# AdaLN block with a gated scan and a mixture of experts: the attention half scheduled as a deeper software pipeline, with a direct Silu gate and more row buffers

### What does this kernel compute?

```python
sa, ca, ga, sb, cb, gb = (silu(c) @ wmod) split in six; |ga|, |gb| raised to 0.25 at least
h = layernorm(x) * (1 + ca) + sa                      # x: 2 x 2048 x 256
def attn(x):                                          # D = 256, F = 768
    xn = rmsnorm(x) * w_mix
    g, v, d = xn @ Wg.T + bg, xn @ Wv.T + bv, xn @ Wd.T + bd
    a = 0.001 + 0.998 * sigmoid(d)
    s[t] = a[t] * s[t-1] + sigmoid(g[t]) * tanh(v[t])  # scan over the 2048 tokens
    x = x + s
    xn = rmsnorm(x) * w_ffn
    return x + (silu(xn @ W_gate.T) * (xn @ W_up.T)) @ W_out.T
x = x + ga * attn(h)
h = layernorm(x) * (1 + cb) + sb
p = softmax(h @ router); the best 2 of 8 experts for each token
moe = sum over them of p_e * (gelu(h @ w1[e]) * (h @ v1[e])) @ w2[e] + bias   # F = 704
out = x + gb * moe
```

### What was edited?

The work is the same, in another order. TensorE does the last three of a block's twelve gate/up products one step later, each behind one of the first three projections of block r, and the transposes of the second norm come behind these. Both output products follow each other, between gate/up products. Each pair of transposes is taken apart. The router's ranks move one step later. The loop of two turns over steps 3 and 4 is written out.

ScalarE makes the gate with Silu, and VectorE multiplies it with the up product once; the sigmoids of the projections are made from a tanh of half the argument (VectorE's 0.998, 0.001 become 0.499, 0.5; one more ScalarE pass of 128x512 makes the sigmoid of g). The last low part of hidden goes from VectorE to GpSimd, the low parts of the gate/up and output weights from GpSimd to VectorE. x_again has two buffers, the second norm its own xn2_sb, and the store of x_again is issued by SyncE. At the start the modulation weights come in two pieces, in another order of loads, and the statistics and the centring of a block's first norm are done up to three steps ahead. At the end, expert 0's w1/v1/w2 are split right behind the last output product, and GpSimd's w2 splits come behind its last scatter.

Core of the diff (the lists of the steps before are in the kernel above; only their new form is shown, with removed lines left out as "..."):

```diff
+RING_STEP = [
+    ("gvd", 0, 0), ("gu", -2, 9), ("gvd", 0, 1), ("gu", -2, 10), ("gvd", 0, 2), ("gu", -2, 11), ("gvd", 0, 3), ("gvd", 0, 4),
+    ("gvd", 0, 5), ("gu", -1, 0), ("gu", -1, 1), ("out", -2, 0), ("out", -2, 1), ("gu", -1, 2), ("gu", -1, 3), ("gu", -1, 4),
+    ("gu", -1, 5), ("gu", -1, 6), ("gu", -1, 7), ("gu", -1, 8),
+]
+TP_STEP = [("xn2", -1, 0), ("xn2", -1, 1), ("h2", -3, 0), ("h2", -3, 1), ("state", 0, 0), ("state", 0, 1), ("xn", 1, 0), ("xn", 1, 1)]
...
-        x_again = at("x_again", [P, TPB, D], F32)
+        x_again = at("x_again", [P, 2, TPB, D], F32)
...
+        xn2_sb = at("xn2_sb", [P, TPB, D], F32)
...
-        gg_sb = at("gg_sb", [P, 2, BLK], F32)
...
-        def body(step, stages):
-
-            for r in range(-1, 3):
-                step(r, None)
...
+            sp.dma_start(ct[:], cond_t).then_inc(cond_in, 16)
+            load_wmod(0, 0, BLK)
+            load_x(0)
+            sp.dma_start(vec[:], vecs).then_inc(vec_in, 16)
+            sp.dma_start(gvd_raw[:], gvd_t.rearrange("(k p) n -> p k n", p=P)).then_inc(raw_in[0], 16)
+            load_wmod(1, BLK, 6 * D)
+            sp.dma_start(cn[:], consts).then_inc(cn_in, 16)
+            load_x(1)
+            sp.dma_start(gu_raw[:], gu_t.rearrange("(k p) n -> p k n", p=P)).then_inc(raw_in[1], 16)
+            sp.dma_start(rw_sb[:], router).then_inc(consts_in, 16)
...
+            def step(r):
+                if on(r):
+                    gvd(r, 0)
+                if on(r - 2):
+                    gate_up(r - 2, 9)
+                if on(r):
+                    gvd(r, 1)
+                if on(r - 2):
+                    gate_up(r - 2, 10)
+                if on(r):
+                    gvd(r, 2)
+                if on(r - 2):
+                    gate_up(r - 2, 11)
+                if on(r - 1):
+                    xn2_transposes(r - 1, 0)
+                    xn2_transposes(r - 1, 1)
+                if on(r):
+                    gvd(r, 3)
+                    gvd(r, 4)
+                if on(r - 4):
+                    rank_tokens(r - 4)
+                if on(r - 3):
+                    h2_transposes(r - 3, 0)
+                    h2_transposes(r - 3, 1)
+                if on(r):
+                    gvd(r, 5)
+                if on(r - 1):
+                    gate_up(r - 1, 0)
+                    gate_up(r - 1, 1)
+                if on(r - 3):
+                    router_logits(r - 3)
+                if on(r - 2):
+                    ffn_out(r - 2, 0)
+                    ffn_out(r - 2, 1)
+                if on(r - 1):
+                    gate_up(r - 1, 2)
+                    gate_up(r - 1, 3)
+                    gate_up(r - 1, 4)
+                if on(r):
+                    state_transposes(r, 0)
+                    state_transposes(r, 1)
+                if on(r - 1):
+                    gate_up(r - 1, 5)
+                if on(r + 1):
+                    xn_transposes(r + 1, 0)
+                if on(r - 1):
+                    gate_up(r - 1, 6)
+                if on(r + 1):
+                    xn_transposes(r + 1, 1)
+                if on(r - 1):
+                    gate_up(r - 1, 7)
+                    gate_up(r - 1, 8)
+
+            pe.wait_ge(cond_rep, 1)
+            pe.wait_ge(wmod_in[0], 16)
+            modulation(0, 0)
+            modulation(1, 0)
+            pe.wait_ge(wmod_in[1], 16)
+            for b, n in [(0, 1), (1, 1), (0, 2), (1, 2)]:
+                modulation(b, n)
+            for r in range(-1, 12):
+                step(r)
...
+            def gvd_activation(q, n):
...
+                at_column = kind * KD + c
+                if kind == 1:
+                    act.activation(tv_sb[:, c, :], bank("gvd", q, n), ACT.Tanh,
+                                   bias=vec[:, V_BIAS + at_column:V_BIAS + at_column + 1]).then_inc(gvd_act, 1)
+                    act.wait_ge(gvd_act, q * 3 * KD + n)
+                    act.activation(sg_sb[:, c, :], sg_sb[:, c, :], ACT.Identity, bias=half[:, 0:1], scale=0.5).then_inc(sigmoid_r, 1)
+                else:
+                    act.activation((sg_sb, None, dec_sb)[kind][:, c, :], bank("gvd", q, n), ACT.Tanh,
+                                   bias=half_bias[:, at_column:at_column + 1], scale=0.5).then_inc(gvd_act, 1)
...
-            def gate_sigmoid(q, m):
-                act.wait_ge(gu_mm, q.v * 2 * KFA + 2 * m + 1)
-                if q.n >= 1 or m >= 2:
-                    act.wait_ge(gg_r, q.v * KFA + m - 1)
-                act.activation(sig_sb[:, m % 2, :], bank("gu", q, 2 * m), ACT.Sigmoid).then_inc(sig_r, 1)
...
+            def gate_silu(q, m):
+                act.wait_ge(gu_mm, q * 2 * KFA + 2 * m + 1)
+                if q >= 1 or m >= 2:
+                    act.wait_ge(hf_r, q * KFA + m - 1)
+                act.activation(sig_sb[:, m % 2, :], bank("gu", q, 2 * m), ACT.Silu).then_inc(sig_r, 1)
...
+            def step(r):
+                if on(r):
+                    gvd_activation(r, 0)
+                if r == 0:
+                    split_out()
+                if on(r - 1):
+                    xn2(r - 1)
+                if on(r - 2):
+                    hidden_hi(r - 2, 3)
+                if on(r):
+                    gvd_activation(r, 1)
+                if on(r - 1):
+                    xn2_hi(r - 1, 0)
+                    xn2_hi(r - 1, 1)
+                if on(r - 2):
+                    hidden_hi(r - 2, 4)
+                    gate_silu(r - 2, 5)
+                if on(r):
+                    gvd_activation(r, 2)
+                if on(r - 3):
+                    h2_copy(r - 3, 0)
+                    h2_copy(r - 3, 1)
+                if on(r - 2):
+                    hidden_hi(r - 2, 5)
+                if on(r):
+                    gvd_activation(r, 3)
+                    gvd_activation(r, 4)
+                    gvd_activation(r, 5)
+                if on(r - 1):
+                    gate_silu(r - 1, 0)
+                if on(r + 1):
+                    front(r + 1)
+                if on(r - 3):
+                    router_exp(r - 3)
+                if r == 9:
                     act.wait_ge(out_mm, NBLK * 2)
                     split_w13_hi(act, 0, 0)
                     split_w2_hi(act, 0, 0)
...
+                if on(r - 1):
+                    hidden_hi(r - 1, 0)
+                    gate_silu(r - 1, 1)
+                if on(r + 1):
+                    xn(r + 1)
                 if r == -1:
                     copy_rows()
...
+                if on(r - 1):
+                    hidden_hi(r - 1, 1)
+                if on(r + 1):
+                    xn_hi(r + 1, 0)
+                if on(r - 1):
+                    gate_silu(r - 1, 2)
+                if r == -2:
+                    split_gvd()
+                if on(r + 1):
+                    xn_hi(r + 1, 1)
+                if on(r):
+                    middle(r)
+                if on(r - 1):
+                    hidden_hi(r - 1, 2)
+                    gate_silu(r - 1, 3)
                 if r == -1:
...
+                    split_gu()
+                if on(r - 1):
+                    gate_silu(r - 1, 4)
+
+            split_gvd()
+            for r in range(-1, 11):
+                step(r)
+            split_w13_hi(act, 1, EXPW)
+            split_w2_hi(act, 1, EXPW)
...
             def hidden(q, m):
 
-                v.wait_ge(sig_r, q.v * KFA + m + 1)
-                v.tensor_tensor(gg_sb[:, m % 2, :], bank("gu", q, 2 * m), sig_sb[:, m % 2, :], ALU.mult).then_inc(gg_r, 1)
-                v.wait_ge(gu_mm, q.v * 2 * KFA + 2 * m + 2)
-                if q.n >= 1 or m >= 2:
-                    v.wait_ge(hid_l, q.v * KFA + max(m - 1, 0))
-                v.wait_ge(gg_r, q.v * KFA + m + 1)
-                v.tensor_tensor(hf_sb[:, m % 2, :], bank("gu", q, 2 * m + 1), gg_sb[:, m % 2, :], ALU.mult).then_inc(hf_r, 1)
+                v.wait_ge(sig_r, q * KFA + m + 1)
+                v.wait_ge(gu_mm, q * 2 * KFA + 2 * m + 2)
+                if q >= 1 or m >= 2:
+                    v.wait_ge(hid_l, q * KFA + m - 1)
+                v.tensor_tensor(hf_sb[:, m % 2, :], bank("gu", q, 2 * m + 1), sig_sb[:, m % 2, :], ALU.mult).then_inc(hf_r, 1)
 
...
+            def step(r):
+                if on(r - 3):
+                    softmax_start(r - 3)
+                if r == 10:
+                    split_w13_lo(v, 0, 0, pieces=[1])
+                if on(r - 1):
+                    hidden(r - 1, 0)
+                if on(r):
+                    scan(r, 1)
+                if on(r - 3):
+                    top2(r - 3)
+                if on(r - 2):
+                    add_ffn(r - 2, 0)
+                if on(r - 3):
+                    place_top2(r - 3)
+                if on(r):
+                    keep_last(r)
+                if on(r - 2):
+                    add_ffn(r - 2, 1)
+                if r == -2:
+                    first_rows(0)
+                if on(r - 2):
+                    gate_xo(r - 2)
```

(194 more changed lines are left out.)

653 lines of the change are left out of this document (226 added, 427 removed).

### What does the profiler show before the change?

The page is one execution under the profiler, slowest core; times in us unless marked ns, Lnnn a source line. Parts: engine busy times, 40 slices in busy tenths (PEclk is TensorE's granted clock), DMA queues, the critical chain, the costliest instruction groups (busy, mean ns, idle before and its releaser), DMA issues.

```text
span 955.0 us, 20303 instructions
## 1 busy us (share of the span) xinstructions
PE 837.5 (88%) x5017; PEld 744.2 (78%) x5018; DVE 622.6 (65%) x1688; ACT 363.2 (38%) x658; POOL 443.8 (46%) x438
## 2 busy tenths in 40 slices
PE   5558899988989989523999999999999999999994
PEld 2447888877878978522898998989989899899994
DVE  3775798878888677462556556565565756655653
ACT  2736465546455342221224224242242423322221
POOL 1434364756658566573234434344343434433333
PEclk9869999989999979755999999999999999999997
DMA  7000402202010220446122424325242121212221
GB/s 266 23 23 1 138 23 68 90 24 89 28 61 34 79 68 35 157 154 213 30 43 37 127 45 117 55 34 134 38 127 45 34 45 34 44 34 44 34 45 16
DMA packets 48928, 65.22 MB, mean 68 GB/s; under 512 B 4928, under 2 KB 43968, under 8 KB 48896
## 3 DMA queue, kind: packets, MB, share of 16 engines
q1 hardware_dynamic: 30704, 41.83, 14.9%
q0 software_dynamic: 13392, 18.27, 9.6%
q10 hardware_dynamic: 4800, 4.74, 1.5%
HBM read 41.28 MB, written 23.54 MB: 68 GB/s over the span
## 4 chain that ended last, share of the span: by engine, by line
PE 63%; POOL 9%; DVE 9%; issue 7%; ACT 6%; DMA 3%; ACTq 0%; DVEq 0%; SPq 0%; POOLq 0%
PE ps L1309 13%; PE ps L1311 13%; PE ps L1310 13%; PE ps L1342 5%; PE ps L454 4%; PE ps L455 4%; PE ps L456 4%; POOL routed L1169 3%; POOL hid_lo L369 3%; ACT squares L652 2%; PE ps L1318 2%; DMA out_rows<-y_moe,tok_moe 1%; DVE h_sb L884 1%; ACT xn_sb L668 1%; DVE stats L863 1%
## 5 line engine op out<-in xcount | busy, mean ns | idle before, releaser
L1309 PE MATMUL ps<-w_moe_hi,xT_moe_hi 128*128 x426 | 167.4, 393 | 1.3 <-DVE xT_moe_lo L1441 1.3
L1495 POOL TENSOR_TENSOR y_moe<-y_moe 128x256 f32<-128x256 f32 x71 | 51.8, 729 | 240.4 <-DVE y_moe L1459 240.4
L1311 PE MATMUL ps<-w_moe_lo,xT_moe_hi 128*128 x426 | 161.4, 379 | 0.0
L1310 PE MATMUL ps<-w_moe_hi,xT_moe_lo 128*128 x426 | 161.2, 378 | 0.0
L1501 POOL DMA_INDIRECT out_rows<-y_moe,tok_moe x71 | 111.0, 1564 | 33.2 <-issue 32.8
L1400 ACT ACTIVATE hidT_hi<-ps 128x768 fp32r<-128x768 f32 x71 | 57.7, 812 | 163.6 <-PE ps L1342 163.6
L1309 PE MATMUL ps<-w_moe_hi,hidT_hi 128*128 x355 | 106.6, 300 | 2.3 <-issue 2.3
L1394 ACT ACTIVATE gelu_moe<-ps 128x704 f32<-128x704 f32 x71 | 53.8, 758 | 133.8 <-PE ps L1311 133.8
L1311 PE MATMUL ps<-w_moe_lo,hidT_hi 128*128 x355 | 101.0, 284 | 0.0
L1310 PE MATMUL ps<-w_moe_hi,hidT_lo 128*128 x355 | 100.5, 283 | 0.0
L1459 DVE SCALAR_TENSOR_TENSOR y_moe<-ps,gate_moe,gates 128x256 f32<-128x256 f32 x142 | 62.1, 479 | 52.6 <-PE ps L1357 46.6
(11 more groups left out here) (197 smaller groups left out, 2035.1 us busy)
## 6 DMA issues: line engine op xcount, KB each, us to landing
raw<-in_w SPq DMA_DIRECT2D x8, 1408.0 KB
x_moe<-routed SPq DMA_DIRECT2D x74, 132.5 KB, 2.3
raw<-in_w SPq DMA_DIRECT2D x8, 640.0 KB
x_sb<-in_x SPq DMA_DIRECT2D x8, 512.0 KB, 4.4
x_again<-in_x SPq DMA_DIRECT2D x8, 512.0 KB, 3.7
out_rows<-x_again ACTq DMA_DIRECT2D x8, 512.0 KB
wmod_sb<-in_wmod SPq DMA_DIRECT2D x1, 1536.0 KB, 6.6
gu_raw<-in_gu_t SPq DMA_DIRECT2D x1, 1536.0 KB, 13.2
```

The costliest lines, as they stand in the source:

```text
L1309: pe.matmul(dst, a_hi, b_hi, start=first, stop=False)
L1310: pe.matmul(dst, a_lo, b_hi, start=False, stop=False)
L1311: return pe.matmul(dst, a_hi, b_lo, start=False, stop=last)
```

### How fast was the old version?

| what | value |
|---|---|
| median of 3 runs | 955.04 us (954.33 to 958.66) |
| the profiled execution's own time | 956.73 us |
| its span | 955.0 us |
| mean granted TensorE clock (share of 2.4 GHz) | 0.937 |
| TensorE busy over the span | 837.5 us (88%) |
| VectorE busy | 622.6 us (65%) |
| ScalarE busy | 363.2 us (38%) |
| GpSimd busy | 443.8 us (46%) |

### What was expected?

TensorE was taken to bound the first 447 us, with gaps left by other engines' ordering. Gains of 16 (middle), 9 (start) and 8 us (end) sum to 33 us, from 955 to 922 us, range 904 to 940.

### Faster or slower?

Change in run time: -3.9%.

The kernel after takes 919.09 us (median of four runs, 918.68 to 919.83) against 955.68 us before (954.33 to 958.66 in the same comparison): a ratio of 0.9614, 95% interval 0.9589 to 0.9638. The profiled execution took 918.68 us, its span is 916.9 us against 955.0.

What follows compares the result with a forecast made beforehand.

Steps and rivals of the forecast that it cites:

- The step for the middle: Middle of the attention half: less VectorE work and earlier xn make steps about 38.5 us, 2.3 us less in seven: 16 us.
- The step for the start: Start: the 7.1 us wait for second-norm rows gets covered, modulation and statistics come earlier; 9 us gained.
- The step for the end: End of the attention half: last residual, base row and splits move off the chain or ahead; 8 of some 12 us gained.
- The count of 0 for ScalarE: Attention half: an added ScalarE pass twice a block and possible table loads cost 0, ScalarE being busy 23 of 41 us.
- The way to the other side: Attention steps: ScalarE's and GpSimd's in-order lists hold a bank 2 us more a step, giving about 962 us; slower: 0.05.

### Why was the prediction right in its sum, and which of its steps were wrong?

The forecast was 922 us, the kernel takes 919.1 us. The sum was right while its terms were not: it held 16 us for the middle of the attention half, 9 us for the start, 8 us for the end, and the spans show 24.4, 23.4 and minus 12.6 us, with 2.9 us more from the expert half. That they add up to so near the forecast is luck.

**The main cause** of the gain is that TensorE waits less in the attention half. In the middle it stood idle 19.3 of 321.6 us before and 4.5 of 297.2 us after, at a granted clock of 0.99 in place of 0.95: 14.8 us less idle, and 9.6 us less busy for the same products. Two parts of the change make this together: the gate by Silu with one multiplication on VectorE, and the new lists, which are the orders in which the engines take their work. With the gate by Sigmoid and two multiplications put back into the new lists the middle took 321.5 us, as long as before (time 942.9 us). With Silu put into the old lists it took 311.0 us (time 943.2 us), and with the sigmoids of the projections also made from a tanh it took 307.4 us (time 944.1 us). All together take 297.2 us, so in the middle the new lists gain nothing without the gate, the gate gains 11 to 14 us without the new lists, and the two together 24 us. The rest of the gain is the start, 23.4 us. In times: the gate is worth about 12 to 13 us in the old lists and 24 us in the new ones. The new lists bring the first norm's rows before TensorE asks for them: the wait fell from 18.8 to 1.5 us, while with Silu in the old lists 15.8 us of it stayed. The gate keeps TensorE from waiting for its banks, the five PSUM buffers that its products go to: with the old gate in the new lists it waited 8.5 us in four times for the bank that VectorE's first multiplication frees. Whether that is because VectorE has less to do, or because ScalarE frees this bank now, no run parts.

**The step for the middle**: it said that VectorE has little slack, that 0.69 us times six come off it and that the first norm's rows come early, which turns steps of 40 to 41 us into steps of 38.5, 2.3 us less in each of seven. That both parts matter was right, and so, nearly, was the step after: cut at the first projection of each block, it takes 38.9 us on average, with no idle time of TensorE left and a granted clock of 1.00. The step before was misread. It was taken from windows cut at round times, which hold fewer products than a step; cut at the same events, the steps took 40.8, 44.9, 42.5 and 43.7 us, with a granted clock of 0.92 in the second. So a step became 4.1 us shorter and not 2.3: in four steps TensorE lost 11.2 us of idle time and 5.0 us of busy time, at a granted clock of 1.00 in place of 0.97, and the second of these stood in no term of the forecast. These four steps hold 16.2 of the 24.4 us; 8.0 us lie ahead of them, and what is behind them takes as long as before (91.4 and 91.5 us). Deferring the last three gate/up products has its share: without that, and with the sixth Silu moved to fit, the kernel took 929.8 us, 10.7 us more. Without that fit it took 940.0 us, since the Silu, late in ScalarE's list, held a bank for 14.7 us in six waits.

**The step for the start** was mis-sized: 9 us said, 23.4 us found. The first projection came 8.0 us earlier, as the modulation and statistics promised. The fill behind it, from there to the first gate/up product, shrank by another 15.4 us. Of the forecast's reasons one was there: the first three projections of the next block now run while the second norm's rows are made, which covers the wait of 7.1 us. The other was missed: the second scan of the first block took 7.57 us before, beside GpSimd's 6.85 us split of the gate/up weights, and takes 1.28 us after, when that split is VectorE's. TensorE stood behind that scan, and from the first projection to the state transposes it is now 13.2 us in place of 21.3. These reasons are read from the traces; no run undid the start. That it has nothing to do with the gate is shown by the run with the old gate, which kept the start's gain (22.6 and 29.3 us).

**The step for the end failed, in sign too.** It said that the residual, the base row (the bias added to the residual, to which the experts' results go) and the splits of expert weights come off the critical chain or ahead, and that 8 of 12 us are won. In fact the passage from the last output product to the first expert product grew by 12.6 us (48.8 to 61.4 us). The residual no longer waits for scatters and ScalarE's splits are off the chain; the base row is still on it, with 2.4 us in place of 4.8. But the forecast looked at what left the chain and not at who waits for the thing that was put last. GpSimd's split of expert 0's w2 went behind all scatters; SyncE waits for it, 23.9 us, to reload the buffer, and the pad rows stand behind that in SyncE's list. Before, SyncE waited for it too, 19.4 us, but it was done before the pads could go. With only this split put ahead of the last scatters, the passage was 51.5 us and the kernel took 909.2 us, 9.9 us less than after.

Even then the passage is 2.7 us longer than before, so the 8 us of relief do not show at all. No run was made on this; the traces show where they went. From the end of the residual until the last block's rows have their slots it takes 20.2 us in place of 24.1, but the residual starts 2.2 us later behind the last output product, so the slots come only 1.7 us earlier (27.7 in place of 29.4 us behind that product). Then GpSimd has eight scatters of the last block to do, right behind the eight of the block before. The last one ends 42.1 us behind the last output product in the kernel before, 41.6 us in the kernel after, and 45.0 us with the split moved, whose own 3.6 us then stand ahead of the scatters.

**The count of 0 for ScalarE**, for its added passes and table loads, held. The fear was table loads of Silu against Tanh; the kernel after has 14 up to the first expert row and one more for the experts' Gelu, as many as before. The Trainium skill, "ScalarE activation tables: per-element evaluation and per-set limits", section "What a function is on this engine", says that two functions in different sets are one load of 1283 ns apart and two in one set need none. The trace agrees: every load takes 1283 ns. The tanh form of the sigmoids keeps the number down (15 loads with it in the old lists, 27 without). It costs passes in return, and those two kernels took 944.1 and 943.2 us.

**The way to the other side**, lists that hold a bank up by 2 us more a step, did not come with this change. It is real, though: with the three products undeferred and the late Silu, the kernel lost 21 us, with 14.7 us of waits of up to 2.5 us on a bank; taking the late Silu in time gave half of it back.

The second norm's own row buffer has no part: without it the kernel takes 917.9 us.

### What carries over to other kernels?

When a hand-ordered list is changed, ask of each item that is moved back who waits for it, on every queue, and what stands behind that wait in the queue's own order; a DMA queue that waits for one buffer holds all that is issued after it. Before expecting a gain from taking work off one engine, look whether the order lets the bottleneck use it: here the same saving of about 4 us of VectorE a step was worth 13 us in one order and 24 us in the other. Cut both traces at the same events and compare stretch by stretch, since a right total can hide a term of the wrong sign. Measure a step from one event to its next occurrence, and count the products in it: windows at round times made steps of 40.8 to 44.9 us look like 40 to 41.

### What did the runs show of the hardware?

In these traces some operations of VectorE and GpSimd, each with two inputs in SBUF, held each other up. Timeline of the kernel before in the first block (start, duration, engine, line, operation), where the second scan stands beside a split on GpSimd:

```profile
42.84 6.85 POOL L1134 TENSOR_TENSOR gu_lo<-gu_raw,gu_hi 128x3072 fp32r<-128x3072 f32 x1
43.20 7.57 DVE L900 TENSOR_TENSOR_SCAN sg_sb<-dec_sb,carry,tv_sb 128x512 f32<-128x512 f32 x1
```

The same scan in the kernel after:

```profile
34.05 1.28 DVE L959 TENSOR_TENSOR_SCAN sg_sb<-dec_sb,carry,tv_sb 128x512 f32<-128x512 f32 x1
```

Beside GpSimd's split, which ends at 49.69 us, the scan ends only 1.08 us after it. In the other direction the base row on GpSimd, 2.4 us by its median, took 4.81 us beside VectorE's splits in the passage of the kernel before. The Trainium skill, "SBUF — State Buffer", section "SBUF: two separate sides", states it, for a VectorE operation with two SBUF inputs against a GpSimd operation that reads SBUF, as an exclusive lock of a port pair for a whole instruction rather than a shared bandwidth. The 7.57 us agree with that: the scan's end lies about one scan of 1.28 us behind the split's.

In these builds Silu beside Sigmoid brought table loads (27 in place of 14), beside Tanh it did not (15). The expert half, whose code is the same in all eight kernels, took 504.9 to 508.2 us; differences of a few microseconds between times should be read with that in mind.
